# Expert stage: affinities loaded before a spread, norm statistics moved to steps 5 and 6, gates made, turned and stored one step earlier

### Which function is being tuned?

```python
def _L0_ffn_ref(x, centroids, expert_biases, Ws_up, Ws_down, W_up, W_down):
    ...
    shared = jax.nn.silu(xf @ Ws_up) @ Ws_down
    aff = xf @ centroids.T
    biased = aff + expert_biases
    _, idx = jax.lax.top_k(biased, TOP_K)
    sel = jnp.take_along_axis(aff, idx, axis=1)
    w = jax.nn.sigmoid(sel)
    w = w / (jnp.sum(w, axis=-1, keepdims=True) + 1e-08)
    cw = jnp.zeros((T, E), dtype=x.dtype).at[jnp.arange(T)[:, None], idx].add(w)
    h = jax.nn.silu(jnp.einsum('td,edf->etf', xf, W_up))
    y = jnp.einsum('etf,efd->etd', h, W_down)
    routed = jnp.einsum('etd,te->td', y, cw)
    return (shared + routed).reshape(B, S, D)
...
x = x + _L0_xattn_ref(_layernorm(x, axis=-1), ctx_1024, ctx_1024, ...)
x = x + _L0_ffn_ref(_layernorm(x, axis=-1), ...)
x = x + _L1_xattn_ref(_layernorm(x, axis=-1), ctx_1024, ctx_1024, ...)
x = x + _L1_ffn_ref(_layernorm(x, axis=-1), ...)
```

### Which lines change?

Five operations are put elsewhere in their engines' order; none is added or removed. The load of the affinities (SyncE, step 5) is issued before the spread of that step and not behind it. Their tanh moves on ScalarE from the end of step 4 to step 5, behind that step's silu, and the squares and fourth powers behind it from steps 5 and 6 to 6 and 7. The norm statistics of chunk c+3 move on VectorE from steps 8 and 9 to 5 and 6. GpSimd makes the gates at the head of step 11, before the low half of group 10 and not behind it; VectorE turns them in step 11 instead of 12, and ScalarE's queue stores them in step 12 instead of 13. The first chunk keeps its old steps, but for the statistics.

```diff
 # gpsimd
                 def step(n, r, chunk):
                     i = r % GROUPS
+                    if i == 11 and live(n, 0, turns) and n >= GROUPS and exists(chunk(0) + 1):
+                        routing.gates_of(pool, nc.gpsimd, "pool", chunk(0) + 1)
                     if live(n, 1, turns) and (r - 1) % GROUPS in low_by_pool:
...
-                        if i == 11 + late:
+                        if i == 12 and first:
                             routing.gates_of(pool, nc.gpsimd, "pool", c + 1)
 # sync
                     wait_apart(sp, gated, c * FULL + (i + 1 - SPREAD), idle["sp"])
-                    routing.spread_gates(sp, (r // GROUPS) % 3, i)
                     if i == 5 and c > 0 and exists(c + 1):
                         routing.load_affinities(sp, c + 1)
+                    routing.spread_gates(sp, (r // GROUPS) % 3, i)
 # vector
-                    if live(n, 0, turns) and exists(chunk(0) + 1) and i == (13 if n < GROUPS else 12):
+                    if live(n, 0, turns) and exists(chunk(0) + 1) and i == (13 if n < GROUPS else 11):
                         routing.turn_gates_in_blocks(dve, chunk(0) + 1)
...
                     if exists(c + 3):
-                        if i == 8:
+                        if i == 5:
                             stats_of(c + 3)
-                        if i == 9:
+                        if i == 6:
                             aggregate(c + 3)
 # scalar
                             nc.scalar.activation(flat(pu[k]), flat(pu[k]), ACT.Silu).then_inc(silued, 1)
+                    if i == 5 and not first and live(n, 0, turns) and exists(c + 1):
+                        routing.tanh_of(act, c + 1)
...
-                    if not first and i == 4:
-                        routing.tanh_of(act, c + 1)
...
-                    if i == (4 if first else 5):
+                    if i == (4 if first else 6):
                         routing.squares(act, c + 1)
-                    if i == (5 if first else 6):
+                    if i == (5 if first else 7):
                         routing.fourth_powers_on(act, c + 1)
-                    if i == 13 + late:
+                    if i == (14 if first else 12):
                         routing.store(act, c + 1, (r // GROUPS + 1) % 3)
```

### What does the profiler show before the change?

How to read it: one execution, slowest core, us unless ns; L and a number is a source line. 1 busy time by engine, 2 the same in 40 slices (tenths; PEclk the granted TensorE clock), 3 DMA queues, 4 the chain that set the end, 5 groups by cost and what they waited for, 6 DMA issues and landing times. The chain is left out here.

```text
span 1231.5 us, 28405 instructions
## 1 busy us (share of the span) xinstructions
PE 1187.9 (96%) x9635; PEld 956.9 (78%) x9635; DVE 1077.8 (88%) x2101; ACT 928.4 (75%) x1601; POOL 719.5 (58%) x801
## 2 busy tenths in 40 slices
PE   8999999999999999999999999999999999899997
PEld 6888887777877777777777777777777788799976
DVE  6999998997978989889889888888798897889996
ACT  5899998888777776777776777767777777777762
POOL 4667677865545735755646547457455333477773
PEclk9999999999999999999999999999999999999999
DMA  6411111107897898898888878878988989111004
GB/s 151 105 36 30 34 30 32 35 14 183 191 217 184 201 224 194 199 227 195 205 208 202 211 191 206 224 183 197 219 200 208 215 190 207 40 32 32 23 2 137
DMA packets 120711, 178.92 MB, mean 145 GB/s; under 512 B 22160, under 2 KB 83160, under 8 KB 120600
## 3 DMA queue, kind: packets, MB, share of 16 engines
q1 hardware_dynamic: 110688, 171.43, 57.7%
q10 hardware_dynamic: 9912, 6.10, 1.8%
HBM read 161.75 MB, written 15.73 MB: 144 GB/s over the span
## 5 line engine op out<-in xcount | busy, mean ns | idle before, releaser
L1432 ACT CAST e_mh<-e_m 128x1024 fp32r<-128x1024 f32 x256 | 267.4, 1044 | 69.9 <-DVE e_m L1350 68.4
L1350 DVE TENSOR_TENSOR e_m<-shared,raw 128x1024 f32<-128x1024 f32 x171 | 207.7, 1214 | 64.3 <-ACT shared L1424 37.2
L1234 POOL TENSOR_TENSOR e_ml<-e_m,e_mh 128x1024 fp32r<-128x1024 f32 x80 | 198.3, 2479 | 103.0 <-ACT e_mh L1432 101.5
L1361 DVE TENSOR_TENSOR e_ml<-e_m,e_mh 128x1024 fp32r<-128x1024 f32 x176 | 235.4, 1338 | 1.9 <-ACT e_mh L1432 1.5
L1424 ACT ACTIVATE shared<-shared 128x1024 f32<-128x1024 f32 x171 | 172.1, 1007 | 67.0 <-PE shared L1475 57.3
L1504 PE MATMUL e_py<-e_mh,wdh 128*128 128x512 f32 x512 | 203.1, 397 | 3.2 <-DVE held L1309 3.2
L1505 PE MATMUL e_py<-e_mh,wdl 128*128 128x512 f32 x512 | 202.6, 396 | 0.0
L1508 PE MATMUL e_py<-e_ml,wdh 128*128 128x512 f32 x512 | 165.8, 405 | 16.0 <-DVE e_ml L1361 13.3
L1473 PE MATMUL shared<-r_xh,wuh 128*128 128x512 f32 x348 | 137.7, 396 | 0.1
L1475 PE MATMUL shared<-r_xl,wuh 128*128 128x512 f32 x348 | 137.5, 395 | 0.0
L1474 PE MATMUL shared<-r_xh,wul 128*128 128x512 f32 x348 | 137.5, 395 | 0.0
(11 more groups left out here) (276 smaller groups left out, 2781.6 us busy)
## 6 DMA issues: line engine op xcount, KB each, us to landing
raw<-gates_scratch SPq DMA_DIRECT2D x512, 256.0 KB, 6.0
x_res<-in_x_dram SPq DMA_DIRECT2D x64, 64.0 KB, 1.8
xcT<-in_ctxT_dram SPq DMA_DIRECT2D x64, 64.0 KB, 2.0
held<-in_ctx_dram SPq DMA_DIRECT2D x32, 128.0 KB, 2.1
y_scratch<-held SPq DMA_DIRECT2D x60, 64.0 KB
raw<-y_scratch SPq DMA_DIRECT2D x15, 256.0 KB, 9.9
x_scratch<-held SPq DMA_DIRECT2D x56, 64.0 KB
raw<-x_scratch SPq DMA_DIRECT2D x14, 256.0 KB, 7.6
```

The source lines that it names most:

```text
L1234: nc.gpsimd.tensor_tensor(flat(ml[k][:]), flat(m[k][:]), flat(mh[k][:]).bitcast(F32), ALU.subtract).then_inc(m_low[1], 1)
L1350: nc.vector.tensor_tensor(flat(m[r % 3][:]), flat(pu[r % 3]), flat(gt[i % SPREAD]), ALU.mult).then_inc(gated, 1)
L1361: nc.vector.tensor_tensor(flat(ml[k][:]), flat(m[k][:]), flat(mh[k][:]).bitcast(F32), ALU.subtract).then_inc(m_low[0], 1)
L1432: nc.scalar.copy(flat(mh[k][:]), flat(m[k][:])).then_inc(m_high, 1)
```

### How long did it take before?

| what | value |
|---|---|
| median of 3 runs (lowest, highest) | 1232.77 us (1232.37, 1237.66) |
| the profiled execution's own time | 1233.29 us |
| its span | 1231.5 us |
| TensorE matmul busy | 1187.9 us (96%) |
| VectorE busy | 1077.8 us (88%) |
| ScalarE busy | 928.4 us (75%) |
| GpSimd busy | 719.5 us (58%) |
| queue of the spreads, share of 16 DMA engines | 57.7% |
| 512 spread transfers of 256 KB, issue to landing (median) | 6.0 us |

### What was predicted before the run?

TensorE was taken to set the expert stage's pace. A gain of 1.5 to 2.5 us per chunk against about 1.4 lost was put at net 0.5 to 1.5, about 15 us on 15 chunks: 1218 us, range 1200 to 1238.

### Faster or slower?

New time over old: 1.0118, so slower.

The changed kernel takes 1246.14 us (median of 4 runs, 1245.46 to 1250.52) beside 1232.57 us for the kernel before: a ratio of 1.0118, 95% interval 1.0084 to 1.0152. The prediction was 1218 us, faster.

What follows compares the result with a forecast made beforehand.

Steps and rivals of the forecast that it cites:

- ScalarE's wait for the affinities should go: Expert stage, ScalarE before its tanh: most of its 2.1 us wait per chunk (29.4 us over 14 chunks) should go.
- The earlier group 5 should bring spread 9 forward and give 1.5 to 2.5 us per chunk: Expert stage: group 5 gated earlier frees spread 9's buffer, so group 9's low half is ready 1.5 to 2.5 us sooner.
- the transfers stay as many: DMA transfers: their number is unchanged, given as why spreads might still land as late as now, leaving 1.4 us unpaid.
- Gates ahead of GpSimd's low half of group 10 should cost about 1.4 us, to be paid by an earlier group 9: GpSimd, group 10: low half ends near 613.0, TensorE took it at 611.54; about 1.4 us lost unless earlier group 9 pays.
- The net of 0.5 to 1.5 us per chunk: Expert stage, per chunk: expected gain after the loss at group 10, about 1 us on 15 chunks, 15 us.
- The way to the other side, 1254 us if the spreads land as late as before: Spreads still late: the 1.4 us on 15 chunks stand unpaid, 21 us, giving 1254 us; chance of slower 0.18.

### Why was the prediction wrong?

The main cause is the place of one load on one queue. The affinities are loaded in four strided pieces, and such a transfer keeps about a quarter of the 16 DMA engines busy: where this load and two row stores of the same kind stand together, the DMA share is 0.27 for 2 us. Issued ahead of the spread of step 5, the load runs apart from those row stores, and the DMA share, by microsecond and as a mean over the chunks, falls below half twice in a chunk instead of once: around the steps that feed groups 5 to 9 the DMA engines stand idle 3.38 us per chunk instead of 2.48, and each chunk takes 48.96 us instead of 48.05. With the load put back behind the spread, and all else of the change kept, the ratio to the kernel before was 1.0007 (0.9984 to 1.0031); with only the load moved on the kernel before, and the tanh, squares and fourth powers that follow from it, 1.0088 (1.0056 to 1.0120).

- **ScalarE's wait for the affinities should go: right, and worth nothing.** It went, from 29.4 us in 700. With the load put back it was still down to 4.8 us, group 5 was multiplied 1.58 us earlier, and the time stayed that of before: group 9 came only 0.22 us earlier, as its spread landed only 0.22 us sooner. VectorE waited less for ScalarE and more for spreads instead: in the change the first wait fell from 47.5 to 6.5 us, and the second rose from 34.9 to 78.4.
- **The earlier group 5 should bring spread 9 forward and give 1.5 to 2.5 us per chunk: this is the step that failed.** I took the issue of the spread to be set by when its buffer comes free. It was set by what the queue and the DMA engines could move between steps 5 and 9. Already in the kernel before, spread 9 was issued 1.95 us after its buffer came free (at 12.56 and 10.61 us, counted as a mean from VectorE's turn of the sums in step 2) and landed at 22.13. With the load put back the buffer came free 1.58 us earlier, and the issue began 0.19 earlier. In the change the buffer came free 0.66 us earlier, at 9.95, and the issue began 0.58 later, at 13.14: the multiply of group 9 came 0.34 us later (22.59 against 22.25), that of group 8 0.52 us later (18.93 against 18.41), and TensorE's matmuls waited 24.2 us for low halves instead of 13.9.
- **I counted transfers and not their shape.** My sum took moving the load as free, since the transfers stay as many. With the affinities laid out so that the load is one plain block (and their store in two halves), the same change was faster than the kernel before, at a ratio of 0.9915 (0.9883 to 0.9948), and then its place no longer made a difference that could be measured: 0.9906 (0.9865 to 0.9946) behind the spread. With the load in strided pieces, the place made the difference between 1.0007 and 1.0118.
- **The Trainium skill has the rule that would have warned me.** DMA: Bandwidth & Descriptors, section "Rules for kernel authors", says that an outermost dimension smaller than 16 confines a transfer to at most that many DMA engines. The load's outermost dimension is 4; a share of 0.27 of 16 engines agrees with it, and so do the gain from 128 partitions outermost and the 5 semaphore updates that the trace records for each strided load, against 16 for a plain one.
- **It is not the wait for the store.** In the change the queue stops for 7.6 us, in 700, until the affinities' store has landed. With that wait removed, by reading an older buffer, the ratio was 1.0134; with the plain load the wait was 14.4 us and the ratio 0.9915. Nor is it by itself that the spread of step 5 is late: with the row stores moved ahead of it too, it was issued later still (2.82 us after the turn on average, against 1.06), and the ratio was 1.0027 (1.0006 to 1.0048).
- **Gates ahead of GpSimd's low half of group 10 should cost about 1.4 us, to be paid by an earlier group 9: right in kind, too large in size.** With only the gates made, turned and stored earlier the kernel measured 0.9993 (0.9968 to 1.0019). TensorE's wait for GpSimd's low halves rose from 8.3 to 17.1 us, 0.6 us per chunk (for that of group 10 from nothing to 12.2, 0.9 per chunk); in the change the gates took 0.61 us there and not 1.06, and the low half 2.40 and not 2.81. It was paid for: with the gates stored a step earlier, the next chunk's first spread was issued 1.07 us earlier (counted from the same turn), group 9 was multiplied 0.95 us earlier, and TensorE's wait for VectorE's low halves fell from 24.9 to 13.5 us.
- **The net of 0.5 to 1.5 us per chunk does not follow from its terms.** A gain of 1.5 to 2.5 us less a loss of 1.4 leaves 0.1 to 1.1, about 9 us on 15 chunks, or 1224 us in place of 1218. This slip did not turn the outcome: even with the load put back, no net gain was left (1.0007).
- **The way to the other side, 1254 us if the spreads land as late as before, named the right condition and the wrong price.** The spread of group 9 did land no earlier, but the loss did not come from the low half of group 10: with the gates made, turned and stored as before, and the rest of the change kept, the ratio was still 1.0121 (1.0077 to 1.0165).

What stays open: why the strided transfers cost more apart than together. The queue's timeline shows pairs of spreads behind a strided store taking 2.84 us to issue in a chunk of the change, and 3.08 in one of the kernel before, instead of 1.15, as if the queue were held until the busy quarter of the engines had drained. Added up over spreads 5 to 9, the pairs took 8.0 us per chunk to issue before, 8.7 in the change, 8.0 with the load put back and 6.6 with the plain load, which fits; but with the row stores moved beside the load they took 7.2, less than before, and that kernel was not faster (1.0027). So this is an inference, and no run isolated it. Nor did a run tell the plain load's shape from its shorter issue, 0.80 us instead of 1.15 for the two transfers, or from the store in two halves.

### What carries over to other kernels?

Before moving a transfer on a queue that feeds the critical engine, look at the DMA share in the microsecond in which it runs: here one that kept about a quarter of the engines busy held the stream back, and more so in one place than in the other. Try a layout that spreads it over all engines first, and only then think of its place. And a wait that is removed ahead of a stretch in which the queue is behind is worth only what that stretch lets through: look at when the queue gets to the next transfer, and not only at when its buffer comes free.

### What was not expected of the hardware?

- Two loads of 64 KB each, once per chunk in the midst of 256 KB transfers, moved the time of a kernel of 1.2 ms by 2%: plain instead of strided, they took the change from 1.0118 to 0.9915 of the time before, by another layout of 128 KB in DRAM and a store in two halves.
- VectorE's add of the sums to the residual (two inputs, 128x512) took a mean of 1174 ns in the kernel before and 2167 ns in the change, where GpSimd's low half of group 10 runs beside most of it and not only beside its start, while GpSimd's gates, no longer beside that add, fell from 1031 to 614 ns. In both timelines of one chunk the add ends 0.55 us after that low half (611.39 and 610.84 before, 617.20 and 616.65 in the change). The Trainium skill, in SBUF — State Buffer, section "SBUF: two separate sides", calls the port that VectorE and GpSimd share an exclusive lock, held for the whole instruction and also taken by VectorE operations with two SBUF inputs; these durations agree. With only the gates made, turned and stored earlier the add took 2169 ns as well, at a ratio of 0.9993, so it showed in no time; what it costs by itself was not isolated.
